# Batch tails as a stream of their own in a woven three-stage attention and expert kernel

## The chip, the cores and the metric

The kernel runs on one core of a Trainium2 chip. Its engines each run a program of their own and wait for one another by semaphores: PE multiplies matrices, DVE is VectorE, ACT is ScalarE, POOL is GpSimd, SP issues most of the transfers. The metric is the device time of one execution in microseconds (us), here the median of several runs.

## What is computed

The input is 4 images of 256 channels and 32 x 32 points, which become 4 batches of 1024 tokens. Cut to its core, the reference is:

```python
# 1. full attention (f), after a group norm over 32 groups of channels
q, k, v = hf @ wq.T + bq, hf @ wk.T + bk, hf @ wv.T + bv
x = x + (softmax(q @ k.T * C ** -0.5) @ v @ wo.T + bo)
# 2. local and global attention (m), on layer-normed tokens
scores = where(abs(pos - pos.T) > 16, -inf, ql @ kl.T * SCALE)       # 8 heads of 32
local = layer_norm(softmax(scores) @ vl)
summ = softmax(q_global_tokens @ kg.T * SCALE) @ vg                  # 16 global tokens
glob = layer_norm(softmax(qs @ key(summ).T * SCALE) @ value(summ))
t = t + concat(local, glob) @ out_w.T + out_b
# 3. experts on layer-normed tokens: the 2 best of 8 by gate
gate = layer_norm(t) @ Wg
for e in range(8):
    t = t + gw[:, e] * ((silu(x @ W[e]) * (x @ V[e])) @ W2[e])
```

All matrices of stages 1 and 3 are multiplied as a high and a low part (three products for one), which is why most PE work is in the helper at L706.

## The kernel before

**Streams.** Every engine's program for the two attention stages is written as generators, one for each stream, that give up control at the end of each step: `f` (full attention of one batch), `m` (local and global attention), `r` (routing). One string of letters, ORDER, put together from FIRST, TURN twice and LAST_TURN (L94 to L97), says in what order the steps of the streams follow each other, the same on all engines. Batch 0's full attention runs first by itself. Then `f` of batch 1 is woven with `m` of batch 0 (FIRST), `f` of 2 with `m` of 1 and `r` of 0 (TURN), `f` of 3 with `m` of 2 and `r` of 1 (TURN), and at last `m` of 3 with `r` of 2 and 3 (LAST_TURN). Each stage of the weave is one row of the table below.

**Names of the jobs.** In `f`: gm, gv are the group means and variances by a product with a constant matrix, gavg; g0, g1 and v0, v1 the folded queries and values; S0 to S7 the scores, T0 to T7 their transposes, O0 to O7 the outputs, X0 and X1 the transposes of the normed tokens. In `m`: s1 is the global tokens' scores (DVE takes their maximum, ACT the exponential), k, q, w the keys, queries and values, t1 and ax the summary, sm its projection, L0 to L15 the local score blocks, LT their transposes, LP the outputs of two blocks. Then the tail: a2 (scores of every token against the global ones), lt (local rows turned, for their statistics), a2t (weights turned), gl (global rows' squares), U0 to U7 (the output projection of 128 tokens each, which DVE scales and adds to `tb`: "combine"), and at last the statistics of the finished rows (`norm_last`), whose normed form ACT writes to `xr` and SP stores. In `r`: DVE chooses the two best gates, PE counts (rk), DVE enters the positions (`posi`, L1764), and POOL scatters 16 lists for a batch into a table in memory (L628).

**Slots.** Full attention has two PSUM tensors of its own (1024 numbers a row); the streams `m` and `r` share two more. The class Plan (from L108) gives each job its slot in the order of the string, and what must be drained before a slot is filled again, by semaphores that count jobs.

**POOL** (L562 to L695) has one queue for all of this: in a turn the scatters of one batch, the bias add of the next batch's rows (L594), the subtractions of the maxima (L581) and the norms (L586) of the local rows, in this order. In the last stage it also splits the first expert's weights into low parts (L609).

**SP** (L479 to L560) issues the loads in order: channels, tokens, the windows of values, row stores of each batch (`keep`, L520), the weights of expert e into `raw` (`load_raw`, L508).

**After the attention stages** the counts of the experts become a table of 71 tiles; each tile's rows are gathered from memory by the scattered lists (L661), multiplied with its expert's weights, and added to the output (L670).

Of the kernel before, what the change touches and what calls it, by code (L numbers as in the profile page):

```python
# [25 lines left out]
ALU = mybir.AluOpType  # L26
# [3 lines left out]
P = 128  # L30
B, C, N = 4, 256, 1024
CC = C // P
# [23 lines left out]
D = 8  # L56
# [4 lines left out]
def full_steps(b):  # L61

    steps = [["gm"], ["gv"], ["g0", "g1"], ["v0", "v1"], ["S0", "S1"]]
    for i in range(NT):
        steps += [[f"T{i}"], [f"S{i + 2}"] if i + 2 < NT else [], [f"O{i}"]]
    return steps + [["X0"], ["X1"]]


def mix_steps(b):

    extra = {0: ["kv"], 1: ["qk"], 2: ["vm"], 3: ["gg"], 11: ["a2_0"], 12: ["a2_1"], 13: ["lt0"]}
    steps = [["s1", "k0", "k1"], ["q0", "q1"], ["w0", "w1"], ["t1", "ax"], ["L0", "L1", "sm", "L2", "L3"]]
    for i in range(NB):
        steps.append([f"LT{i}"] + extra.get(i, []) + ([f"L{i + 4}"] if i + 4 < NB else []))
        if i % 2:
            steps.append([f"LP{i // 2}"])
    steps += [["a2t0", "gl0"], ["lt1", "a2t1", "gl1"]]
    n = NT // ROUTES[b]
    for j in range(ROUTES[b]):
        steps += [[f"U{t}", f"U{t + 1}"] for t in range(n * j, n * (j + 1), 2)] + [[]]  # L80
# [7 lines left out]

ROUTES = [1, 1, 1, 2]
STREAMS = {"f": full_steps, "m": mix_steps, "r": route_steps}  # L90
# [3 lines left out]
TAIL = 7  # L94
FIRST = "fmfmfmmmfmfmffmfmfmmfmfmfmffmmmfmmmmmmfmffmmffmffmfmfmfmmfmfffmff"
TURN = "mmrmffmfrrfmmfmffmfmmmmmmfmfmfmfmfmmmmmfmfmfmfmfmfmfmfmfffmmfmfffmfmff"
LAST_TURN = "mrmrmmrmmmmmmmmmmmmmmmmmmmmmmmmmmmmmmmrmmrrmmrrr"  # L97
ORDER = "f" * (5 + 3 * NT + 2) + FIRST + TURN + TURN + LAST_TURN

# [97 lines left out]
def build(nc, a, out):  # L197
# [4 lines left out]
    with top:  # L202
# [3 lines left out]
        def sb(name, shape, dt=F32, stack=top):  # L206
# [37 lines left out]
        xr = Vw[:, NB - NT:NB, :]  # L244
# [11 lines left out]
        a2T = shared4[:, LSN:LSN + LTN].rearrange("p (j t n) -> p j t n", j=2, t=4)  # L256
# [17 lines left out]
                          (("st", NT, [6]), ("mv", NT, [2]), ("vr", 2 * NT, []), ("nt", 2 * NT, []), ("rs", 2 * NT, []), ("nm", NT, [])))  # L274
                 for s in ("full", "mix", "last")}
# [94 lines left out]
        early_loaded = sem("early_loaded")  # L370
        late_loaded = sem("late_loaded")
# [4 lines left out]
        pre_dve = sem("pre_dve")  # L376
        held = sem("held")
# [6 lines left out]
        done_of = {"f": full_done, "m": mix_done, "r": route_done}  # L384
        drained_of = {("f", "A"): sem("full_act_drained"), ("f", "D"): sem("full_dve_drained"),
                      ("m", "A"): sem("mix_act_drained"), ("m", "D"): sem("mix_dve_drained"), ("r", "D"): sem("route_dve_drained")}
# [1609 lines left out]
```

## Time and profile before

| | us |
|---|---|
| median of 3 runs | 1534.14 (1526.49 to 1534.44) |
| profiled execution | 1526.19 |
| its span | 1524.4 |
| PE busy | 1358.0 (89%) |
| VectorE busy | 779.8 (51%) |
| GpSimd busy | 558.1 (37%) |
| ScalarE busy | 465.1 (31%) |
| experts, 821.10 to 1524.40 | 703.30 |

The span is the time from the first to the last event in the trace; times of rows are counted from its start. A share of busy time is a mean over stages of different kinds: up to 24.64 us constants are loaded and prepared, up to 116.40 batch 0's full attention runs alone, then the woven stages follow, and from 821.10 the experts.

### The profile page before, as it was taken

To read this page: it belongs to the slowest core of one execution; us is meant where nothing else is said; L and a number is where in the kernel's file an instruction comes from. 1 tells how busy PE (TensorE), PEld (TensorE's weight loads), DVE (VectorE), ACT (ScalarE), POOL (GpSimd) and SP (SyncE) were. 2 spreads that over 40 slices of the span, in tenths; PEclk is the share of its full clock that TensorE was granted. 3 is DMA by queue.
4 is the path that set the end of the run, shared out by engine and by line. 5 is a ranking of instruction groups with operands and counts; after the bars stand their busy time and mean duration, and the time that the engine had idled before them with its cause. 6 is when DMAs were issued, how large, how long until landed. Compare 5 with 4: busy or idle time off the path is not lost.

```text
span 1524.4 us, 27697 instructions
## 1 busy us (share of the span) xinstructions
PE 1358.0 (89%) x8416; PEld 1159.5 (76%) x8417; DVE 779.8 (51%) x2174; ACT 465.1 (31%) x902; POOL 558.1 (37%) x381
## 2 busy tenths in 40 slices
PE   5979999798997999888744999999889999999997
PEld 4865888577884788756633888888778888888886
DVE  4554677757787577745671333333323333333332
ACT  1323343233433243336511222222222222222222
POOL 1010330026300542036234622277678573832211
PEclk9999999999999999988966999999999999999999
DMA  7000200211001200041034321114332341121111
GB/s 201 1 28 4 65 2 1 80 41 34 1 25 59 45 25 1 3 143 36 1 64 103 109 35 29 28 23 112 97 108 67 74 111 32 23 34 28 28 15 18
DMA packets 69283, 73.72 MB, mean 48 GB/s; under 512 B 21185, under 2 KB 61505, under 8 KB 69153
## 3 DMA queue, kind: packets, MB, share of 16 engines
q1 hardware_dynamic: 43264, 53.66, 12.0%
q0 software_dynamic: 15680, 18.69, 7.6%
q10 hardware_dynamic: 10224, 0.08, 0.3%
q8 instruction: 44, 0.72, 0.2%
q14 instruction: 71, 0.57, 0.2%
HBM read 48.22 MB, written 18.30 MB: 44 GB/s over the span
## 4 chain that ended last, share of the span: by engine, by line
PE 47%; DVE 6%; POOL 4%; issue 3%; DMA 2%; POOLq 2%; ACT 1%; SPq 0%; ACTq 0%; DVEq 0%
PE ps L706 35%; PE ps L1117 3%; POOL WS L643 2%; PE ps L958 1%; PE ps L814 1%; PE ps L1094 1%; DMA out_tokens<-YB,YI 1%; POOLq L679 1%; DMA expert_lists<-ent,posi 1%; DMA raw<-in_W 1%; POOL WS L647 1%; PE ps L862 1%; PE ps L928 1%; PE ps L778 0%; POOL WS L609 0%
## 5 line engine op out<-in xcount | busy, mean ns | idle before, releaser
L706 PE MATMUL ps<-WS,XTh 128*128 x1136 | 390.0, 404 | 10.3 <-POOL WS L647 9.1
L1931 DVE TENSOR_TENSOR HB<-SA,ps 128x512 f32<-128x512 f32 x142 | 97.6, 687 | 398.6 <-ACT SA L1332 398.6
L706 PEld LDWEIGHTS ps<-WS,XTh 128*128 128x128 f32 x1136 | 215.7, 190 | 57.4 <-issue 11.8
L706 PE MATMUL ps<-WS,HTh 128*128 x1136 | 238.3, 293 | 0.3 <-issue 0.3
L706 PE MATMUL ps<-WS,XTl 128*128 x568 | 225.8, 398 | 0.0
L1332 ACT ACTIVATE SA<-ps 128x512 f32<-128x512 f32 x142 | 84.9, 598 | 433.9 <-PE ps L706 433.9
L670 POOL DMA_INDIRECT out_tokens<-YB,YI x71 | 113.3, 1595 | 204.0 <-DVE YB L1941 155.2
L706 PEld LDWEIGHTS ps<-WS,HTh 128*128 128x128 f32 x1136 | 185.2, 190 | 0.5 <-issue 0.5
L628 POOL DMA_INDIRECT expert_lists<-ent,posi x64 | 61.6, 963 | 277.6 <-DVE posi L1764 259.6
L706 PE MATMUL ps<-WS,HTl 128*128 x568 | 160.2, 282 | 0.0
L706 PEld LDWEIGHTS ps<-WS,XTl 128*128 128x128 f32 x568 | 108.2, 191 | 18.9
L661 POOL DMA_INDIRECT XB<-normed_rows,EN x71 | 69.7, 982 | 133.4 <-issue 60.5
L706 PEld LDWEIGHTS ps<-WS,HTl 128*128 128x128 f32 x568 | 108.3, 191 | 0.0
L647 POOL TENSOR_TENSOR WS<-raw,WS 128x2048 f32 x21 | 96.6, 4599 | 6.2 <-POOL WS L643 6.2
L1935 DVE TENSOR_TENSOR HTl<-ps,HTh 128x512 fp32r<-128x512 f32 x142 | 97.0, 683 | 0.9 <-ACT HTh L1336 0.9
L581 POOL TENSOR_TENSOR shared<-shared,lmx 128x384 f32<-128x384 f32 x48 | 39.4, 825 | 153.5 <-DVE lmx L1554 153.1
L643 POOL TENSOR_TENSOR WS<-raw,zeros 128x2048 f32 x21 | 82.2, 3916 | 17.3 <-SPq L555 10.0
L1117 PEld LDWEIGHTS ps<-ident,HB 128*128 128x128 f32 x568 | 71.4, 141 | 19.7 <-issue 0.4
L1117 PE MATMUL ps<-ident,HB 128*128 128x128 f32 x568 | 85.9, 274 | 0.0
L1336 ACT ACTIVATE HTh<-ps 128x512 fp32r<-128x512 f32 x142 | 84.3, 594 | 1.7 <-PE ps L1117 1.7
L586 POOL TENSOR_TENSOR shared<-shared,lrc 128x384 f32<-128x384 f32 x64 | 52.7, 826 | 62.7 <-DVE lrc L1561 62.7
L1191 ACT ACTIVATE xin<-ps,sms 128x1024 f32<-128x1024 f32 x32 | 35.7, 1115 | 115.4 <-issue 59.1
(312 smaller groups left out, 2558.8 us busy)
## 6 DMA issues: line engine op xcount, KB each, us to landing
raw<-in_W SPq DMA_DIRECT2D x16, 1024.0 KB, 10.2
raw<-in_V SPq DMA_DIRECT2D x8, 1024.0 KB, 8.4
Vw<-loT SPq DMA_DIRECT2D x8, 640.0 KB, 6.5
xin<-in_x SPq DMA_DIRECT2D x4, 1024.0 KB, 5.0
xb<-in_xtok SPq DMA_DIRECT2D x4, 1024.0 KB, 6.7
out_tokens<-tb SPq DMA_DIRECT2D x4, 1024.0 KB, 4.8
normed_rows<-Vw SPq DMA_DIRECT2D x4, 1024.0 KB, 7.0
EN<-expert_lists ACTq DMA_DIRECT2D x71, 1.0 KB, 1.7
```

The source lines that it names most:

```text
L586: pool.tensor_tensor(Ls[:, k], Ls[:, k], lrc[:, k].unsqueeze(2).to_broadcast([P, PAIRS, KB]), ALU.mult).then_inc(lp_ready, 1)
L628: pool.indirect_dma_start(out=lists, out_offset=bass.IndirectOffsetOnAxis(ap=posi[:, t, s:s + 1], axis=0), in_=ent[:, t, s, :].bitcast(I32 ...
L643: pool.tensor_tensor(to[0], raw[:, k, :], zeros[:, 0:1].to_broadcast([P, WSIZE]), ALU.add).then_inc(hi_ready, 1)
L647: pool.tensor_tensor(to[1], raw[:, k, :], to[0].bitcast(F32), ALU.subtract).then_inc(lo_ready, 1)
L661: pool.indirect_dma_start(out=XB[:, k, :], out_offset=None, in_=xs, in_offset=bass.IndirectOffsetOnAxis(ap=EN[:, k, 0:1], axis=0)).then_in ...
L670: pool.indirect_dma_start(out=out, out_offset=bass.IndirectOffsetOnAxis(ap=YI[:, k, :], axis=0), in_=YB[:, k, :], in_offset=None, compute_ ...
L706: mm = pe.matmul(to, left[l], right[r], start=(k == 0 and n == 0), stop=(k == last and n == 2))
L1117: mm = pe.transpose(bank_h[h][:, t * P:(t + 1) * P], HB[:, h, t * P:(t + 1) * P], ident[:, :])
L1332: act.activation(SA[:, h, :], psums[h][:, 0:512], ACT.Silu).then_inc(silu_done, 1)
L1336: act.activation(HTh[:, u, h], psums[2][:, 512 * h:512 * h + 512].rearrange("p (t n) -> p t n", t=4), ACT.Copy).then_inc(ht_hi, 1)
L1931: dve.tensor_tensor(HB[:, h, :], SA[:, h, :], psums[h][:, 512:1024], ALU.mult).then_inc(hb_done, 1)
L1935: dve.tensor_tensor(HTl[:, u, h], psums[2][:, 512 * h:512 * h + 512].rearrange("p (t n) -> p t n", t=4), HTh[:, u, h].bitcast(F32), ALU.su ...
```

## The change

Five things are changed, all before the expert stage.

1. Each product is a step of its own (g0 and g1, v0 and v1, S0 and S1, s1, k0, k1, q0, q1, w0, w1, t1, ax, and of a local row the transpose, the extra product and the next scores), so that a job of one stream can stand between two jobs of another.
2. The tails are a fourth stream, `t`, with semaphores of their own and the slots shared with `m` and `r`. For batch 3 the tail is two halves of four U jobs, each with its own a2, lt, a2t, gl, norm and row store; the first half is placed among the local rows. The turned weights (`a2T`) and `xr` move to parts of the tensor `Vw` whose values were used by then.
3. gavg has a semaphore of its own, and PE waits for all early constants only behind gm and gv.
4. ACT rounds the two folded weights (`M0h`, `Wovh`), where DVE did.
5. SP issues expert 1's weights ahead of batch 3's row stores.

```diff
-    steps = [["gm"], ["gv"], ["g0", "g1"], ["v0", "v1"], ["S0", "S1"]]
+    steps = [["gm"], ["gv"], ["g0"], ["g1"], ["v0"], ["v1"], ["S0"], ["S1"]]
...
+def finish_steps(b):
+
+    steps = []
+    for part in parts(b):
+        groups = range(part.start // 4, part.stop // 4)
+        steps += [[f"a2_{g}"] for g in groups] + [[f"lt{g}"] for g in groups] + [[name] for g in groups for name in (f"a2t{g}", f"gl{g}")]
+        steps += [[f"U{t}"] for t in part] + [[]]
+    return steps
...
-LAST_TURN = "mrmrmmrmmmmmmmmmmmmmmmmmmmmmmmmmmmmmmmrmmrrmmrrr"
+LAST_TURN = "ttmmmrtrmrmmmmmmmmmmmmmmmmmmmmmmmtmmmmmmmmtmmmtmmtmtttmmmtmmttrmmmmmtrtrttttttrrr"
...
-            sp.dma_start(gavg[:, :], a["gavg"]).then_inc(early_loaded, 16)
+            sp.dma_start(gavg[:, :], a["gavg"]).then_inc(gavg_loaded, 16)
...
+            sp.wait_ge(lo_ready, PARTS)
+            load_raw(1)
             keep(B - 1)
-            sp.sem_inc(raw_ready, PARTS)
-            for e in range(1, E):
+            sp.wait_ge(raw_loaded, 48 * 2)
+            sp.sem_inc(raw_ready, 2 * PARTS)
+            for e in range(2, E):
...
-            pe.wait_ge(early_loaded, 16 * EARLY)
-            steps = woven(f=full, m=mix, r=route)
-            upto(steps, 2)
-
+            steps = woven(f=full, m=mix, t=finish, r=route)
+            pe.wait_ge(gavg_loaded, 16)
+            upto(steps, 2)
+
+            pe.wait_ge(early_loaded, 16 * EARLY)
...
+            act.wait_ge(pre_mm, 1)
+            for ps, hi, by in ((psums[0], M0h, SC0), (psums[1], Wovh, 1.0)):
+                act.activation(hi[:, :, :], ps[:, :].rearrange("p (c n) -> p c n", c=CC)[:, :, 0:C], ACT.Copy, scale=by).then_inc(weights_rounded, 1)
...
             dve.wait_ge(pre_mm, 1)
-            for ps, hi, by in ((psums[0], M0h, SC0), (psums[1], Wovh, 1.0)):
-                ins = dve.tensor_scalar(hi[:, :, :], ps[:, :].rearrange("p (c n) -> p c n", c=CC)[:, :, 0:C], by, None, ALU.mult)
-            ins.then_inc(table_step, 1)
```

**PE, start of the first turn.** These are the jobs s1 (QK), k0 and k1 (lkT), gm (mv_gn), gv (gvv) and q (lqT). Before:

```order
L814 MATMUL ps<-xnT,QK 128x512 x4
L814 MATMUL ps<-xnT,lkT 128x512 x8
L722 MATMUL ps<-mv_gn,gavg 128x2
L726 MATMUL ps<-gvv,gavg 128x2
L814 MATMUL ps<-xnT,lqT 128x512 x8
```

The same jobs on PE in the changed kernel:

```order
L847 MATMUL ps<-xnT,QK 128x512 x4
L847 MATMUL ps<-xnT,lkT 128x512 x4
L754 MATMUL ps<-mv_gn,gavg 128x2
L847 MATMUL ps<-xnT,lkT 128x512 x4
L758 MATMUL ps<-gvv,gavg 128x2
L847 MATMUL ps<-xnT,lqT 128x512 x8
```

The group mean now stands between the two key products, and the group variance behind the second.

**VectorE, the same place.** In the rows of before the statistics of finished rows end (`rs_last`, `nm_last`), then comes the choice (`m` to `ohs`), then the maximum of s1 (`sms`), and what follows its exponential (`srec`):

```order
L1399 SCALAR_TENSOR_TENSOR rs_last<-nt_last,rs_last 128x8
L1407 SCALAR_TENSOR_TENSOR nm_last<-mv_last,rs_last 128x8
L1729 MAX m<-tb 128x8 x8
L1732 MAX_INDEX x<-m,tb 128x8 x8
L1734 TENSOR_TENSOR gd<-m 128x8
L1735 CAST xf<-x 128x16
L1737 TENSOR_TENSOR oh<-i,xf 128x8x8 x2
L1740 TENSOR_TENSOR ohs<-oh 128x64
L1523 TENSOR_TENSOR xsd<-vr_full,rs_full 128x8
L1525 TENSOR_REDUCE sms<-ps 128x1
L1527 RECIPROCAL srec<-ssum 128x1
```

VectorE in the changed kernel, from the same maximum (`st_gn` to `gvv` belong to the next batch's group norm, `mv_last` begins the statistics):

```order
L1604 TENSOR_TENSOR xsd<-vr_full,rs_full 128x8
L1606 TENSOR_REDUCE sms<-ps 128x1
L1509 BN_STATS st_gn<-xin 128x6 x4
L1512 BN_AGGR mv_gn<-st_gn 128x2 x2
L1515 COPY gme<-ps 128x2
L1517 TENSOR_TENSOR gme<-mv_gn,gme 128x2
L1518 TENSOR_TENSOR gvv<-gme 128x2
L1519 TENSOR_TENSOR gvv<-gvv,mv_gn 128x2
L1803 BN_AGGR mv_last<-st_last 128x2 x8
L1487 TENSOR_SCALAR vr_last<-mv_last 128x8
```

The maximum stands first, then the next group norm's means, then the statistics; the choice follows later, behind `srec`.

**PE, local rows of batch 3.** LT is `ident,shared`, LP `shared,Vw`, lt `ident,loT`, a2t `ident,a`, gl `GR`, U `outT,loT` with `OG`. Before, the tail begins behind the last LP:

```order
L958 MATMUL ps<-shared,Vw 128x128 x8
L968 MATMUL ps<-ident,a 128x128 x4
L975 MATMUL ps<-GR,shared 128x128 x4
L918 MATMUL ps<-ident,loT 128x128 x8
L968 MATMUL ps<-ident,a 128x128 x4
L975 MATMUL ps<-GR,shared 128x128 x4
L984 MATMUL ps<-outT,loT 128x264 x2
L985 MATMUL ps<-OG,shared 128x264
```

PE in the changed kernel, from LP3 to U0, with the local scores (`kT,shared`) of rows 12 and 13 between:

```order
L978 MATMUL ps<-shared,Vw 128x128 x8
L1000 MATMUL ps<-ident,loT 128x128 x8
L961 MATMUL ps<-ident,shared 96x128 x4
L898 MATMUL ps<-kT,shared 128x96 x4
L961 MATMUL ps<-ident,shared 96x128 x4
L1017 MATMUL ps<-ident,a 128x128 x4
L898 MATMUL ps<-kT,shared 128x96 x4
L978 MATMUL ps<-shared,Vw 128x128 x8
L1025 MATMUL ps<-GR,Vw 128x128 x4
L961 MATMUL ps<-ident,shared 96x128 x4
L1033 MATMUL ps<-outT,loT 128x264 x2
L1034 MATMUL ps<-OG,Vw 128x264
```

The first half's tail now stands between local rows 8 and 15 instead of behind them.

**SP, end of the attention stages.** `tb` and `Vw` to `out_tokens` and `normed_rows` are batch 3's row stores, `raw` is expert 1. Before:

```order
L523 DMA out_tokens<-tb 128x8x256
L524 DMA normed_rows<-Vw 128x8x256
L510 DMA raw<-in_W 128x2x1024
L510 DMA raw<-in_V 128x2x1024
L510 DMA raw<-in_W 128x8x256
```

SP in the changed kernel:

```order
L527 DMA raw<-in_W 128x2x1024
L527 DMA raw<-in_V 128x2x1024
L527 DMA raw<-in_W 128x8x256
L542 DMA out_tokens<-tb 128x4x256
L543 DMA normed_rows<-Vw 128x4x256
L542 DMA out_tokens<-tb 128x4x256
L543 DMA normed_rows<-Vw 128x4x256
```

The three weight transfers stand ahead of the stores, which are now two for each half.

## Rows read from the trace of the kernel before

**Rows 1.** Busy time by stage: length, each engine, granted clock, DMA share, GB/s.

```profile
core 0: us, PE busy (x) PEld busy (x) DVE busy (x) ACT busy (x) POOL busy (x), PEclk, DMA share, GB/s
116.40:288.87 172.47, 157.69 (x1043) 131.37 (x1043) 114.13 (x296) 60.36 (x98) 30.41 (x33) 0.99 0.09 22
288.87:469.95 181.08, 162.34 (x1047) 135.71 (x1048) 130.47 (x378) 64.50 (x107) 50.27 (x50) 0.95 0.12 33
650.67:696.41 45.74, 35.35 (x157) 22.86 (x157) 22.22 (x102) 22.67 (x45) 20.87 (x19) 0.90 0.44 127
696.41:792.15 95.74, 67.94 (x456) 56.99 (x456) 63.91 (x257) 40.60 (x150) 33.61 (x29) 0.86 0.04 9
821.10:1524.40 703.30, 684.98 (x4116) 599.17 (x4116) 251.58 (x565) 182.83 (x355) 351.83 (x181) 0.99 0.25 54
```

**Rows 2.** Timeline of VectorE, first turn: start, duration, what, [idle before <- releaser].

```profile
290.93 0.64 DVE L1699 BATCH_NORM_AGGREGATE mv_last<-st_last 128x2 f32<-128x6 f32 x8
...
297.38 1.22 DVE L1525 TENSOR_REDUCE sms<-ps 128x1 f32<-128x1024 f32 x1
...
322.06 1.28 DVE L1455 SCALAR_TENSOR_TENSOR gTl<-ps,cols,gTh 128x1024 fp32r<-128x1024 f32 x1 [1.51 <-ACT gTh L1179]
...
327.15 0.18 DVE L1764 CAST posi<-posf 128x16 int32<-128x16 f32 x1
```

**Rows 3.** Timeline of PE, first turn.

```profile
292.37 3.60 PE L814 MATMUL ps<-xnT,lkT 128*128 128x512 f32 x8
299.95 6.24 PE L814 MATMUL ps<-xnT,lkT 128*128 128x512 f32 x8 [3.98 <-ACT shared L1229]
...
357.38 0.60 PE L943 MATMUL ps<-ident,shared 128*96 128x128 f32 x4
```

**Rows 4.** Timeline of GpSimd, first turn (first of 16 scatters, and the bias add).

```profile
328.29 1.15 POOL L628 DMA_INDIRECT expert_lists<-ent,posi  x1 [82.20 <-DVE posi L1764]
...
348.42 4.53 POOL L594 TENSOR_TENSOR tb<-xb,outb 128x2048 f32<-128x2048 f32 x1
```

**Rows 5.** Timelines of PE and of VectorE at the start.

```profile
11.98 0.58 PE L722 MATMUL ps<-mv_gn,gavg 128*128 128x2 f32 x2 [11.98 <-DMA ob<-in_bo]
...
24.64 0.50 PE L706 MATMUL ps<-hTh,M0h 128*128 128x512 f32 x1 [2.97 <-DVE Wovl L1802]
...
21.70 0.69 DVE L1796 TENSOR_SCALAR M0h<-ps 128x512 fp32r<-128x512 f32 x1 [0.43 <-PE ps L1025]
```

**Rows 6.** Waits of PE over the span: us in total, times, longest.

```profile
PE ps L814 <- ACT shared L1229: 7.8, 2, 4.0
PE ps L862 <- DVE suT L1568: 6.9, 4, 1.7
...
PE ps L862 <- ACT shared L1272: 4.6, 4, 1.7
...
PE ps L975 <- ACT shared L1286: 3.8, 3, 1.3
```

**Rows 7.** Timeline of PE, ScalarE and GpSimd, front of batch 3.

```profile
655.52 0.66 PE L1005 MATMUL ps<-ohs,tri 128*128 128x64 f32 x2 [4.85 <-DVE ohs L1740]
...
658.64 4.04 ACT L1295 ACTIVATE Vw<-tb,nm_last,rs_last 128x256 f32<-128x256 f32 x8 [12.59 <-DVEq L1702]
...
669.77 1.00 POOL L628 DMA_INDIRECT expert_lists<-ent,posi  x1 [62.11 <-DVE posi L1764]
...
696.41 0.84 PE L943 MATMUL ps<-ident,shared 128*96 128x128 f32 x3 [2.62 <-POOL shared L586]
```

**Rows 8.** Timeline of VectorE, from the last local rows to the last positions.

```profile
751.14 0.84 DVE L1654 COPY loT<-ps 32x256 f32<-32x256 f32 x2
...
791.98 0.17 DVE L1764 CAST posi<-posf 128x8 int32<-128x8 f32 x1
```

**Rows 9.** Chain that ended last, before the experts: start, us, what.

```profile
801.79 11.02 DMA expert_lists<-ent,posi
```

**Rows 10.** DMA issues, median us to landing: 500 to 535 us, then 785 to 822.

```profile
expert_lists<-ent,posi POOLq DMA_INDIRECT x16, 3.7
...
raw<-in_W SPq DMA_DIRECT2D x2, 1024.0 KB, 20.2
```

More of the change, by code:

```diff
@@ L595, in mix @@
                 yield
-                for i in range(4):
-                    sub(i)
+                yield
+                sub(0)
+                sub(1)
+                yield
+                yield
+                sub(2)
+                sub(3)
                 norm(0)
@@ L601, in mix @@
                 for i in range(NB):
+                    for _ in range(1 + (i < 4) if i + 4 < NB else 0):
+                        yield
                     if i + 4 < NB:
@@ L614, in mix, with finish @@
                         yield
-                for _ in range(len(mix_steps(b)) - len(mix_steps(0)) + TAIL):
+            def finish(b):
+                for _ in finish_steps(b):
                     yield
@@ L1601, in value_maps, with finish, take, now @@
                     dve.tensor_copy(GR[:, :], ps[:, 512:512 + HG]).then_inc(drained, 1)
+                local_max(0)
+                local_max(1)
+                yield
+                token_values()
+                yield
+                local_max(2)
+                local_max(3)
+                local_sum(0)
+                local_sum(1)
+                yield
+                between = {0: token_projections, 1: token_scores_map, 2: value_means, 3: value_maps}
+                for i in range(NB):
+                    if i + 4 < NB:
+                        yield
+                    if i in between:
+                        between[i]()
+                        yield
+                    if i + 4 < NB:
+                        local_max(i + 4)
+                    if i + 2 < NB:
+                        local_sum(i + 2)
+                    yield
+                    if i % 2:
+                        ps = take(f"LP{i // 2}")
+                        for h in (0, 1):
+                            ins = dve.tensor_copy(local_rows(i // 2, h), head_block(ps, h))
+                        ins.then_inc(drained, 1)
+                        yield
+            def finish(b):
+                link = finish_link
+                small = norms["mix"]
+                st, mv, vr, nt, rs, nm = small
+                drained = drained_of["t", "D"]
+                def take(name):
+                    dve.wait_ge(finish_done, PLAN.done("t", b, name))
+                    return slot("t", b, name)
+                def now(e, name):
+                    dve.wait_ge(drained_of["t", e], PLAN.drained("t", b, e, name))
                 def global_max(j):
@@ L1692, in combine @@
                     ins = dve.bn_stats(last[0][:, t, :], tb[:, t, 0:C])
-                    if t % (NT // ROUTES[b]) == NT // ROUTES[b] - 1:
+                    if t + 1 in (part.stop for part in parts(b)):
                         link(ins, hold=True)
@@ L1784, in route @@
                     yield
-            steps = woven(f=full, m=mix, r=route)
+            steps = woven(f=full, m=mix, t=finish, r=route)
             next(steps)
```

321 lines of the change are left out of this document (175 added, 146 removed).

## The prediction

> **What bounds the kernel now.** I read the table of stages first, then the waits of the matrix engine (PE), and then, where a wait ended, the timelines of the engine that released it. The table [rows 1] says which stages can give anything at all. The expert stage is 703 us long and PE is busy for 685 of them; the change leaves its instructions as they are, so it stays at 703. What the change touches lies before 821 us: a first stage where the full attention of batch 1 is woven into the local attention of batch 0 (172.47 us, PE busy 157.69), two turns of the same kind (the first 181.08, PE busy 162.34, VectorE busy 130.47, granted clock 0.95), the front of batch 3 (45.74, PE 35.35), and its local rows with the tail (95.74, PE only 67.94, VectorE 63.91). So PE idles 15 to 19 us in each woven stage and 38 us after 650.67; all gain has to come out of these. VectorE is busy for seven tenths of a turn and limits how much of it can come back.
>
> In a turn two chains set the time. The first is at its start. The row statistics and the top-2 choice of the batch before stand on VectorE from 290.93 to 297.38, and only behind them the maximum of the new score row [rows 2]; the exponential behind that holds a PSUM slot, and k1 waits 3.98 us for it and then runs 6.24 us where k0 took 3.60 [rows 3]. The second goes through GpSimd: the positions are ready at 327.15 [rows 2], 16 scatters start at 328.29, the bias add of 4.53 stands behind them at 348.42 [rows 4], then the local rows' subtractions, and only then PE can turn the first local row, at 357.38 [rows 3]. From positions to that turn are 30.2 us of GpSimd's queue, which the change leaves in the same order. A turn is therefore shorter by as much as the positions come earlier, until PE itself is full.
>
> **The change, part by part.** *Start.* PE's first matmul waited 12 us for the last of all early constants [rows 5]; now for its own constant alone. VectorE still waits for all early constants, one step later, before it casts the biases, so most of these 12 us stay: both group reductions now lie ahead of these constants instead of behind them, by which I estimate the chain to scale and shift 1.5 us shorter. Rounding M0h and Wovh moves to ScalarE (two VectorE roundings from 21.70 at 0.69 [rows 5]); beside VectorE's other two small operations they cost about one 0.69 instead of two. Together -2; bounds 0 and -4, the 2.97 for which PE waited at 24.64 plus 1.
>
> *First woven stage.* With each product its own step, full-attention work stands between dependent local steps. The waits in question come once a stage [rows 6]: 1.7 for the summary's transpose (6.9 in four), 1.15 for L4's slot (4.6 in four), 1.27 for the turned weights (3.8 in three). All three get cover here: -4. Bounds: -8 if other short waits go too, and -1 if finer steps only move them.
>
> *First turn.* Statistics and choice now stand behind s1, k0, gm, k1 on VectorE, so the 3.98 of waiting and the 2.64 of slow k1 go (6.6), and the positions are entered between the two roundings of g instead of behind both (the second is 1.28 and waits 1.51 [rows 2], 2.8). Positions come 9.4 earlier and so does the first local row. Behind it L4's 1.15 and the turned weights' 1.27 are covered. Against that stand new waits: the last full-attention output now has its transposed weights queued on VectorE behind the statistics and norm of the tail, and U3 follows combine 2; I price both together at 1.5, the size of the like waits in [rows 6]. -9.4 - 2.4 + 1.5 = -10.3. Bounds: 0 (the new waits eat all), -18.7 (all of PE's idle time in the turn).
>
> *Second turn.* The wait of k1 is there again (7.8 in two, 3.8 here [rows 6]), and I leave out the slow clock: -3.8 - 2.8 - 2.4 + 1.5 = -7.5, same bounds.
>
> *Front of batch 3.* PE waits 4.85 at 655.52 for the choice [rows 7]; s1, k0 and k1 now stand in this gap. But the wait isn't what ends the stage: GpSimd's scatters start at 669.77, and PE waits 2.62 for GpSimd at 696.41 [rows 7]. Scatters need positions, these need the gates, and the gates come behind the eight row writes of 4.04 on ScalarE [rows 7], which in the new order stand behind the score row's exponential. I get the positions 1 us later, so +1; bounds -4.85 and +4. A wait takes the place of the one removed.
>
> *Local rows and tail of batch 3.* From the last copy of local rows at 751.14 to the last positions at 791.98 VectorE runs one chain, 40.8 us nearly without a hole [rows 8]. Now the first half of that (statistics, norm, four combines, statistics, choice) goes into the loop of local rows. About a third, 14 us, leaves the tail; a full half does not, since parts of the halves overlapped already. Of the 54.7 us before 751.14 VectorE is busy at most 63.9 - 40.8 = 23 [rows 1, 8], so 14 have room, but each local row needs VectorE twice between GpSimd and ScalarE, and each displaced row delays PE. I take half: -7. Bounds: -14 (all hidden) and +2 (nothing hidden, new slot waits).
>
> *Row stores and scatters.* In the chain that ended last one scatter's landing alone is 11.02 us [rows 9]. In that stretch SP has 2 MB of row stores and 3 MB of expert 1's weights in flight, landing after 20 us; another batch's scatters land in 3.7 [rows 10]. Now the weights go out as soon as GpSimd is through with expert 0, in a stage whose DMA engines are 0.04 busy [rows 1], and half of the stores go earlier: the last scatter meets 1 MB. 11.02 - 3.7 = -7.3; bounds 0 and -8.
>
> Here the Trainium skill speaks against me: by its page "DMA: Bandwidth & Descriptors", section "Queues, rings and completion order", each DMA engine takes turns between queue rows a packet at a time, so scatters in GpSimd's own queue would hardly wait for SP's bulk loads. By it this term would be near 0 and the forecast 7 higher. The trace disagrees so far (11.02 beside the loads, 3.7 elsewhere), but has no run in which only the loads are missing.
>
> A second rule against finer steps: "TensorE: Matmul & The Clock Gate", section "A second HAM failure mode: psum-queue depth-cycling", says that small idle times between groups that cycle through PSUM make the clock fall back and cost throughput. What this trace has is a slow product after a wait of 3.98 and a granted clock of 0.95 over a turn full of waits around 1 us [rows 1, 3]; by the rule the woven stages would come out near rival 2.
>
> Sum: -2 - 4 - 10.3 - 7.5 + 1 - 7 - 7.3 = -37. The profiled execution took 1526.19 us (span 1524.4); minus 37 is 1489. It agrees with the fastest of the three runs (1526.49); the other two lie at 1534, so the median, 1534.14, stands 8 above what I sum from. I forecast at the profile's level, rounded up: 1490.
>
> **Rivals.** *1. PE's gaps nearly all close.* Fine steps leave PE nothing to wait for in the woven stages, whose limit then is PE's busy time: -14.8 - 2 x 18.7, with start, front, tail and landing as above (-15): -67, at most; with four fifths of the gaps -57, 1469. For it: VectorE has 50 us of room in a turn. Against: the GpSimd chain of 30 us is untouched.
>
> *2. The tail's VectorE chain takes over.* Between two turns everything waits for statistics, norm and eight combines on VectorE; what is gained at the start of a turn is waited for at its end, and half the terms of the woven stages and the last loop are lost: -37 + 14 = -23, or with nothing left of both turns' gains -37 + 18 + 7 = -12: 1503 to 1514. For it: that chain's 41 us nearly without a hole. Against: in a turn only the end has it.
>
> *3. The early load doesn't do what it is to do:* the scatter lands late for another reason (eight in a row behind each other, or the stores). Then -37 + 7 = -30: 1496.
>
> *4. Slower: finishing jobs hold the slots of the local rows.* The four streams' local, finishing and routing jobs share two PSUM slots. A batch has 16 finishing jobs, now spread one by one between local and full jobs; each keeps its slot until VectorE comes to it, and the next local job waits. At 1.7 us each (the longest of the like [rows 6]), 64 jobs cost at most 109. From 22 of them on the gain is gone, from 27 on it shows as slower; with half, 32 x 1.7 = 54 - 37 = +17, 1543. For it: finishing jobs drain on the engine that is busiest after PE. Against: in the old order they shared the same two slots, and PE's waits there were short [rows 6].
>
> **How the numbers follow.** Forecast 0.45 (range of its own 1478 to 1502), rival 1 0.12, rival 2 0.20, rival 3 0.13, rival 4 0.10. Its own range is two terms off by half of their bounds (the turns' 9, the tail's 7, the front's 4), to either side. Range 1466 to 1522: it leaves out rival 4 and the outer part of 1, with some of 2. About 0.5% (7.7 us) is what a measurement of this kernel can tell from no change. Faster is all of the forecast, 1 and 3, and 0.15 of 2's 0.20: 0.85; same 0.07 (the rest of 2 and a mild 4); slower 0.08.
>
> **What would show it.** Right: k1 behind k0 without a wait; scatters of batch 0 about 30 us after s1 instead of 39.4 and the first local row's turn 30 behind their positions; the last scatter's landing near 4; last stage's loop longer by some 7 and its tail near 27. Wrong: waits of local scores on a slot held by a finishing job, VectorE over nine tenths at a turn's end, a landing that stays at 11, or an expert stage that isn't 703.

## The result, and the profile after

The changed kernel takes 1514.25 us (median of 4 runs, 1508.00 to 1515.66); beside it the kernel before took 1532.31 (4 runs, 1526.49 to 1534.44). The ratio is 0.9887, 95% interval 0.9862 to 0.9913: 18 us faster, where 44 were forecast (1534.14 to 1490). The profiled execution took 1508.0 (span 1506.2), again 18.2 under that of before. So the two traces can be compared stage by stage, cut at the same instructions as [rows 1].

Busy time by stage of the changed kernel, columns as in [rows 1]:

```profile
core 0: us, PE busy (x) PEld busy (x) DVE busy (x) ACT busy (x) POOL busy (x), PEclk, DMA share, GB/s
113.60:284.44 170.84, 157.99 (x1043) 132.54 (x1044) 114.27 (x295) 60.21 (x98) 30.42 (x33) 0.98 0.09 22
284.44:457.63 173.19, 157.66 (x1049) 131.76 (x1049) 127.77 (x379) 64.24 (x107) 50.30 (x50) 0.99 0.12 34
631.89:677.55 45.66, 33.33 (x158) 21.77 (x157) 22.55 (x103) 22.45 (x45) 20.79 (x19) 0.91 0.43 114
677.55:781.10 103.55, 76.16 (x456) 64.23 (x456) 67.17 (x269) 41.20 (x150) 33.63 (x29) 0.76 0.15 50
803.21:1506.20 702.99, 683.87 (x4116) 597.87 (x4116) 251.61 (x565) 183.02 (x355) 351.81 (x181) 0.99 0.24 54
```

The stage of local rows and tail is cut once more, where the last local rows are copied (751.14 before, 751.52 after). First the kernel before, then the changed one:

```profile
696.41:751.14 54.73, 47.43 (x372) 40.95 (x372) 32.46 (x87) 34.86 (x139) 25.91 (x21) 0.93 0.00 1
751.14:791.98 40.84, 20.52 (x84) 16.04 (x84) 31.27 (x170) 5.75 (x12) 7.70 (x8) 0.76 0.09 18
```

```profile
677.55:751.52 73.97, 61.76 (x404) 52.67 (x404) 45.42 (x155) 36.75 (x141) 25.93 (x21) 0.82 0.17 58
751.52:781.09 29.57, 14.40 (x52) 11.56 (x52) 21.75 (x115) 4.46 (x10) 7.71 (x8) 0.62 0.10 31
```

| stage | before | after | difference | forecast term |
|---|---|---|---|---|
| start, to s1 of batch 0 | 116.24 | 113.60 | -2.6 | -2 |
| first woven stage | 172.63 | 170.84 | -1.8 | -4 |
| first turn | 181.31 | 173.19 | -8.1 | -10.3 |
| second turn | 180.49 | 174.28 | -6.2 | -7.5 |
| front of batch 3 | 45.74 | 45.64 | -0.1 | +1 |
| local rows of batch 3 ("loop") | 54.73 | 73.97 | +19.2 | +7 |
| tail of batch 3 | 40.84 | 29.57 | -11.3 | -14 |
| last positions to first expert product | 29.12 | 22.12 | -7.0 | -7.3 |
| experts | 703.30 | 702.99 | -0.3 | 0 |

(Stage ends are the starts or ends of single instructions, so lengths differ from the windows by up to 0.2.) The differences add up to -18.2. All rows but one come within 3 us of the forecast. The exception is the loop: it was to lose 7 to the tail's half put into it and lost 19, so loop and tail together are 8.0 longer instead of 7 shorter.

What a local row meets there is seen on VectorE and the engines that wait for it. Timeline of the changed kernel inside the loop (start, duration, what, [idle before <- releaser]), and the busy times of the stretch, columns as above:

```profile
724.11 0.29 DVE L1766 CUSTOM_DVE_ANT_0 a<-ps,a 128x128 f32<-128x128 f32 x1
...
727.98 0.49 DVE L1790 SCALAR_TENSOR_TENSOR tb<-ps,rs_mix,tb 128x264 f32<-128x264 f32 x1
...
732.48 0.54 DVE L1636 TENSOR_TENSOR shared<-ps,band 128x384 f32<-128x384 f32 x1
732.73 0.59 ACT L1334 ACTIVATE shared<-ps 96x512 f32<-96x512 f32 x1 [5.89 <-PE ps L961]
733.77 0.83 POOL L609 TENSOR_TENSOR shared<-shared,lrc 128x384 f32<-128x384 f32 x1 [10.53 <-DVE lrc L1647]
```

```profile
724.11:732.48 8.37, 6.21 (x34) 4.56 (x34) 7.27 (x34) 2.02 (x9) 0.00 (x0) 1.00 0.00 0
```

From 724.11 to 732.48 VectorE works for the tail's first half alone (squares of the global rows, the joint norm, three of its four combines) and is busy for 7.27 of these 8.37 us. The next local row's band add (L1636) stands behind all of it. GpSimd has idled 10.53 us when that row's reciprocal comes, and ScalarE 5.89 when PE turns a row for it.

### The profile page after: what moved, and what is told of

Read it like the earlier page. It is cut to its first block, busy times and chain, and to the rows that moved or that the text cites. A ratio compares the mean times of both kernels' runs of the same rounds, so it can differ in the third digit from the quotient of the medians.

```text
span 1506.2 us, 27710 instructions
## 1 busy us (share of the span) xinstructions
PE 1356.3 (90%) x8416; PEld 1159.2 (77%) x8417; DVE 776.7 (52%) x2185; ACT 466.1 (31%) x904; POOL 558.2 (37%) x381
## 4 chain that ended last, share of the span: by engine, by line
PE 66%; DVE 11%; POOL 7%; issue 5%; ACT 3%; DMA 2%; POOLq 2%; DVEq 0%; SPq 0%; ACTq 0%
PE ps L738 40%; PE ps L1176 3%; POOL expert_lists L661 3%; PE ps L978 3%; PE ps L847 2%; PE ps L811 2%; PE ps L812 2%; POOL WS L675 2%; PE ps L815 2%; PE ps L800 1%; PE ps L898 1%; PE ps L961 1%; PE ps L1153 1%; PE ps L1010 1%; POOL tb L617 1%
## 5 line engine op out<-in xcount | busy, mean ns | idle before, releaser
L604 POOL TENSOR_TENSOR shared<-shared,lmx 128x384 f32<-128x384 f32 x48 | 39.4, 827 | 152.3 <-DVE lmx L1640 152.0
L978 PE MATMUL ps<-shared,Vw 96*128 96x128 f32 x512 | 69.0, 290 | 6.5 <-ACT shared L1334 2.7
```

The lines of the kernel that those rows point to most:

```text
L978: mm = pe.matmul(ps[:, 512 * u + P * r:512 * u + P * (r + 1)], Vw[0:KB, i - 1 + u, c * P:(c + 1) * P], LTs[:, (i - 1 + u) % 2, r, :], star ...
```

## The experiments

The first theory after the result was that the tail's first half holds PSUM slots of the local rows (rival 4, in the last loop alone; theory B below). The others: VectorE's inserted work delays each local row (theory A, in run 9 theory D); the half-split itself costs work; PE falls to its slower clock (theory C).

How far one trace of this loop can be trusted is seen where its order of steps is that of the changed kernel: it takes 73.97 us there, 73.39 in run 2, 75.16 in run 3 and 72.33 in run 10, at granted clocks of 0.82, 0.83, 0.80 and 0.84. In the kernel before and in runs 4 and 11, with the old order, it takes 54.73, 54.89 and 54.74. So a difference under 3 us between two traces of the new order shows nothing by itself.

**1. The tail joint again.** In `finish_steps` and the three generators that answer to it, both halves share one set of heads behind the last local rows, and the string loses its early `t`s:

```diff
-LAST_TURN = "ttmmmrtrmrmmmmmmmmmmmmmmmmmmmmmmmmtmmmmmmmmtmmmtmmtmtttmmmtmmttrmmmmmtrtrttttttrrr"
+LAST_TURN = "ttmmmrtrmrmmmmmmmmmmmmmmmmmmmmmmmmmmmmmmmmmmmmmmmmtmmmtmtmmmmtttttttttrtttrrtttrrr"
...
-                            norm_both(part)
+                        norm_both(range(NT))
```

> The changed kernel with one part undone: batch 3's tail is again one set of statistics and one norm behind the last local rows, with only the U jobs, the row store and the routing in two halves. In the changed kernel the local rows of batch 3 take 74.0 us from the first row's turn to the last copy of local rows (54.7 before) and the tail from there to the last positions 29.6 (40.8 before), together 7.9 more than before. Theory A (VectorE's queue: the first half's tail work stands in order between the local rows, and each row behind it waits for all of it): local rows back to 54 to 57, tail 40 to 43, 6 to 9 us shorter than the changed kernel. Theory B (finishing jobs hold the two PSUM slots): the same here. Theory C (the lower granted clock, 0.80 to 0.88 in that loop against 1.00 before, is the cause and comes from elsewhere): the loop stays above 65.

Measured: 1513.58, ratio 0.9886 (0.9844 to 0.9927). The loop falls to 57.35, the tail grows to 43.91; together 101.26 against the change's 103.5. Most of the loop's loss comes with the tail's half and goes with it. But the sum stays 5.7 above before, where 6 to 9 us less than the change were expected, and the run ends where the change did.

**2. Slots of their own for batch 3's tail.** Its jobs take the two PSUM tensors of the full attention, which is over by then:

```diff
-            group = placed["f" if s == "f" else "m"]
+            own = s == "f" or (s == "t" and b == B - 1)
+            group = placed["f" if own else "m"]
```

> The changed kernel with batch 3's finishing jobs in the two PSUM tensors of full attention, which are idle by then, so that they take no slot from the local rows. Theory A (VectorE's queue): local rows of batch 3 still take 71 to 75 us, time within 3 us of the changed kernel. Theory B (slots): the loop falls below 64 and the kernel gets 8 to 15 us shorter.

Measured: 1511.31, ratio 0.9887 (0.9867 to 0.9908). Loop of this kernel:

```profile
678.52:751.91 73.39, 60.37 (x404) 52.45 (x404) 45.40 (x155) 36.71 (x141) 25.93 (x21) 0.83 0.17 58
```

73.39 against 73.97, where theory B asked for less than 64: it falls.

**3. Expert 1's weights behind the stores again, all else as changed:**

```diff
+            keep(B - 1)
             load_raw(1)
-            keep(B - 1)
```

> The changed kernel with expert 1's weights issued behind batch 3's row stores again. If these loads are what delays the last scatter: its landing goes from 4 back to 9 to 11 us, PE's wait for the first gather from 13.7 to 20 or 21, the time 6 to 8 us up. If not (the queues take turns, and it was the stores of 2 MB at the end): landing near 4, time within 2 us of the changed kernel.

**4. The kernel before with only the weights moved ahead:**

```diff
+            sp.wait_ge(lo_ready, PARTS)
+            load_raw(1)
...
-            for e in range(1, E):
+            for e in range(2, E):
```

> The kernel before with one part of the change alone: expert 1's weights are issued as soon as GpSimd is through with expert 0, ahead of batch 3's row stores, which stay 2 MB in one piece. If the loads delay the scatter: its landing falls from 11 to 4 or 5 us, the time is 6 to 7 us shorter than before. If the stores do: landing stays at 9 to 11, no change in time.

Measured: the third 1513.56, ratio 0.9894 (0.9873 to 0.9916); the fourth 1522.62, ratio 0.9958 (0.9943 to 0.9973). The chain that ended last, the last scatter's landing (start, us): the changed kernel, then the third run, then the fourth:

```profile
790.90 4.02 DMA expert_lists<-ent,posi
```

```profile
796.51 4.60 DMA expert_lists<-ent,posi
```

```profile
804.56 4.25 DMA expert_lists<-ent,posi
```

Moving the loads alone takes the landing of 11.02 [rows 9] to 4.25, and the stretch from the last positions to the first expert product from 29.12 to 22.49. That is 6.6 of the 7.0 the change gained there. But the third run lands in 4.60 without that move. Half of its 2 MB of stores are gone early, and the other 4 MB (1 MB of stores, 3 MB of weights) are through ahead of the last scatter: the weights, issued from 784.06 us on, take 8.8 us to land, and the last scatter starts at 796.51. So in the changed kernel the place of the weights is not needed for this gain, and the gain is not to be counted twice.

**5. The tail of batch 3 in the exact order of before, the rest of the change kept.** The generators' heads and the last string are those of before, with `t` in place of the old tail steps:

```diff
+    if b == B - 1:
+        heads = [["a2_0"], ["a2_1"], ["lt0"], [], [], ["a2t0"], ["gl0"], ["lt1"], ["a2t1"], ["gl1"]]
...
+LAST_TURN = "ttmmmrtrmrmmmmmmmmmmmmmmmmmmmmmmmmmmmmmmmmmmmmmmmmtmmmtmtmmtmtmtttttttttrtttrrtttrrr"
```

> The changed kernel with batch 3's tail in the old order word for word: statistics of the second half and the second softmax norm stand as before (in the run before this one they had slipped behind the last local rows, which left 101.3 us from the first row's turn to the last positions, against 95.6 before and 103.5 in the changed kernel). If the whole of the 7.9 us comes from how this tail is ordered: 95.5 to 97 us here, 6 to 8 us less than the changed kernel. If 4 us or more remain (99 or above), something outside the tail's order, such as the colder clock behind PE's wait of 8.6 us, makes them.

Measured: 1507.14 (1506.77 to 1508.26), ratio 0.9853 (0.9817 to 0.9888). Loop and tail of this kernel:

```profile
679.11:738.39 59.28, 52.79 (x372) 45.99 (x372) 32.64 (x86) 34.98 (x139) 25.88 (x21) 0.83 0.15 54
738.39:779.13 40.74, 20.96 (x84) 16.32 (x84) 31.10 (x169) 5.75 (x12) 7.71 (x8) 0.78 0.17 44
```

This run splits the loop's +19.2. From before to here VectorE's work is the same (32.46 and 32.64), the clock falls from 0.93 to 0.83, PE's busy time for the same 372 matmuls rises by 5.4, and the loop by 4.6. From here to the changed kernel the clock stays (0.83 and 0.82), VectorE has 12.8 more, and the loop is 14.7 longer, while the tail is 11.2 shorter. So the split itself costs 3.5, and 4.6 are lost with the old order too, with a slower PE. VectorE's work isn't all that the split puts into the loop: PE has 32 matmuls more there, and is busy 9.0 longer. Inside the block shown above PE is not what ends last, though; its third output projection waits for a combine on VectorE:

```profile
729.06 1.16 PE L1033 MATMUL ps<-outT,loT 128*128 128x264 f32 x4 [1.02 <-DVE tb L1792]
```

**6 to 9. VectorE's work or PE's clock?** Run 6 takes the three Newton rounds out of the two norms of the first half of batch 3 (18 small instructions of VectorE in the loop), so those rows are normed only roughly; run 7 keeps PE busy with eight more transposes behind each local row's own; run 9 does both.

```diff
-                    rsqrt(link, (None, None, vr[:, :, lo:hi], nt[:, :, lo:hi], rs[:, :, lo:hi], None))
+                    rsqrt(link, (None, None, vr[:, :, lo:hi], nt[:, :, lo:hi], rs[:, :, lo:hi], None), 0 if b == B - 1 and lo == 0 else NEWTON)
...
+WARM = 8
...
+                    if b == B - 1:
+                        for _ in range(WARM):
+                            pe.transpose(psums[0][:, 0:P], ident[:, :], ident[:, :])
```

> The changed kernel, but the two norms of the first half of batch 3 leave out their three refining steps (18 small VectorE instructions, about 3.6 us; these rows are then normed only roughly). If local rows wait in line behind VectorE's finishing work, the stretch from the first row's turn to the last copy of local rows gets shorter nearly one for one: 74.0 to 70.5 or 71. If VectorE's work is hidden and the clock or the slots set that stretch: less than 1.5 shorter.

> The changed kernel with 8 more transposes of a constant on PE behind each of batch 3's 16 local rows, into a PSUM tensor that nothing else uses by then. If the lower granted clock (0.76 from the first row's turn to the end of the tail, 0.86 before) is the cause of the longer stretch: the clock rises and the stretch falls below 70 us although PE has some 16 us more to do. If the clock only follows from the waits: the stretch stays at 73 to 80.

> The shortened norms (18 small VectorE instructions left out in the first half of batch 3, whose rows are then normed only roughly) together with the 8 extra transposes behind each local row, which held the granted clock at 0.95 in the local rows of batch 3 (71.5 us from the first row's turn to the last copy). Alone, the shortened norms saved only 1.35 us of 74.0, but in that run PE had slow stretches at another place. Theory D (VectorE's finishing work makes the rows wait one for one, and the clock takes or gives some us on top): with the clock held, the 3.6 us show: 67.5 to 68.5. If VectorE's work is hidden: 70.5 or above.

Measured in one execution each: 1509.62, 1510.95, 1508.49. Loops of run 6, run 7 and run 9:

```profile
680.66:753.28 72.62, 63.28 (x404) 54.35 (x404) 42.44 (x136) 36.84 (x140) 25.97 (x21) 0.79 0.17 59
```

```profile
683.28:754.79 71.51, 66.33 (x532) 60.07 (x532) 45.52 (x154) 36.97 (x141) 25.98 (x21) 0.95 0.17 60
```

```profile
683.92:752.19 68.27, 64.51 (x532) 58.44 (x532) 42.46 (x137) 36.89 (x141) 26.04 (x21) 0.98 0.18 63
```

By the mark set beforehand (less than 1.5 us shorter) run 6 spoke against theory A: 3.0 of VectorE's work less, the loop 1.35 shorter. But that is within the spread of this loop, and the clock is lower too (0.79 against 0.82). Run 9 against run 7 comes out as theory D forecast: 3.1 of VectorE's work less, the loop 3.2 shorter. This pair is single traces as well, and the clock isn't quite the same in both (0.95 and 0.98, PE busy 1.8 less); at run 5's rate (4.6 us of loop for 5.4 of PE's busy time) some 1.5 of the 3.2 could be the clock's, by estimate. So the pair supports the theory, without showing that it is one for one. Run 7 against the changed kernel shows the clock's part: 128 more transposes on PE, and the loop is no longer (71.51, where 72.3 to 75.2 stand above), at 0.95 instead of 0.82.

**8. Batch 2's scatters spread among batch 3's local rows,** since PE now waits 8.60 for GpSimd's norm of the first local row at the loop's start (2.62 in [rows 7]), which stands behind 16 scatters in GpSimd's queue:

```diff
+SPREAD = [2, 0, 1, 0, 1, 0, 1, 2, 2, 2, 2, 2, 1, 0, 0, 0]
...
+                        for _ in range(SPREAD[i]):
+                            scatter(B - 2, *late.pop(0))
```

> The changed kernel, but GpSimd issues batch 2's 16 scatters between the local rows of batch 3 and not ahead of them. Front of batch 3: by my reading GpSimd's scatters alone make PE wait 8.6 us for the first row's turn; then the front falls from 45.6 to 37 or 38. The local rows may take up to 4 us longer, since GpSimd stands in their chain: in sum 4 to 8 us less than the changed kernel. Rival: the first row then waits for something else in the same place (ScalarE's exponentials, the bias add): front falls by less than 3.

Measured: 1511.91, ratio 0.9873 (0.9835 to 0.9912), not to be told from the change. PE's first local row, changed kernel and then this run:

```profile
677.55 1.06 PE L961 MATMUL ps<-ident,shared 128*96 128x128 f32 x4 [8.60 <-POOL shared L609]
```

```profile
680.44 1.06 PE L972 MATMUL ps<-ident,shared 128*96 128x128 f32 x4 [2.62 <-POOL shared L617]
```

The front falls from 45.64 to 39.65, as the wait does; the loop takes 4.4 of these 6.0 back (78.39, clock 0.77). Front, loop and tail together are 2.9 shorter, where 4 to 8 were expected.

**10. The turns with the statistics ahead of s1's maximum again:**

```diff
-TURN = "ttmmfmtfmmrfrrfmfmmfmmfmfmffmmfmmmmmmmmmmmmmfmmfmmmfmmmmmmfmmmftmfmfmmmtmfmffmfmftmfmfttffttfftftfftfttftt"
+TURN = "tttrmmfmfmmfrrfmfmmfmmfmfmffmmfmmmmmmmmmmmmmfmmfmmmfmmmmmmfmmmftmfmfmmmtmfmffmfmftmfmfttffttfftftfftfttftt"
```

> The changed kernel, but in both turns the finished rows' statistics and the choice stand on VectorE ahead of the score row's maximum again. My term for this place: k1's wait of 3.9 us in each turn is back, in the first also a slow k1; each turn 4 to 8 us longer, together 8 to 14. Rival (the gain of the turns comes from the finer interleaving further on): together less than 4 longer.

Measured: 1525.81, ratio 0.9971 (0.9952 to 0.9990). The turns take 180.58 and 180.78, against 173.19 and 174.28. PE at the first turn's start in this kernel:

```profile
297.87 0.56 PE L754 MATMUL ps<-mv_gn,gavg 128*128 128x2 f32 x2 [5.54 <-DVE mv_gn L1512]
298.29 5.47 PE L847 MATMUL ps<-xnT,lkT 128*128 128x512 f32 x8
```

Moving these two steps costs 7.4 and 6.5 us, against the turns' gains of 8.1 and 6.2. The wait that comes back stands at gm here, between k0 and k1, and k1 behind it runs 5.47.

**11. The kernel before with batch 3's row stores in halves only:**

```diff
-                sp.wait_ge(xr_ready, (b + 1) * NT)
+                n = NT // ROUTES[b]
+                for j in range(ROUTES[b]):
+                    at = slice(n * j, n * (j + 1))
+                    sp.wait_ge(xr_ready, b * NT + n * (j + 1))
```

> The kernel before with one thing changed: batch 3's row stores in two halves, each as soon as its rows are normed; expert 1's weights stay behind them. In the changed kernel the weights' place made no difference (last scatter's landing 4.6 us with the weights late), in the kernel before it made all of it (11.0 to 4.3). If the scatters only wait while SP's bulk transfers are in flight, and 4 MB get through in time where 5 MB don't: landing 4 to 6 us here too. If the loads alone do it: 9 or above.

Measured in one execution: 1527.58. The last landing takes 6.93, between the two marks (4 to 6 for stores and loads together, 9 or above for the loads alone), and the stretch behind the last positions 25.16, 4.0 less than before.

```profile
807.08 6.93 DMA expert_lists<-ent,posi
```

As in run 3, 4 MB are issued some 13 us ahead of the last scatter, but here the weights take 14.0 us to land instead of 8.8 and are still in flight when it starts. Why they are slower here, no run shows.

**12. The change without what cost time:** runs 5 and 8 together, with three extra transposes behind each local row's own instead of eight.

> All that helped, together: the changed kernel with batch 3's tail in the old order, batch 2's scatters spread between the local rows of batch 3, and 3 extra transposes behind each of these rows to hold the clock. Front 45.6 to about 39.7, local rows from 74.0 to 55 to 58, tail 40.7: 136 to 138.5 for front, rows and tail together, where the changed kernel has 149.2 and the kernel before 141.3. So 10 to 13 us less than the changed kernel, 27 to 31 less than before.

Measured: 1502.42 (1499.68 to 1506.65), ratio to before 0.9827 (0.9800 to 0.9853), whose interval lies below the change's. Front, loop and tail of this kernel:

```profile
636.80:676.45 39.65, 33.30 (x156) 21.74 (x157) 22.52 (x103) 22.45 (x45) 5.50 (x3) 0.99 0.46 133
676.45:736.89 60.44, 55.01 (x420) 49.70 (x420) 32.79 (x87) 35.03 (x138) 42.12 (x37) 0.87 0.16 53
736.89:776.47 39.58, 19.24 (x84) 14.72 (x84) 31.06 (x169) 5.81 (x13) 7.69 (x8) 0.80 0.19 45
```

Together 139.7, against 149.2 in the changed kernel and 141.3 before (136 to 138.5 were expected; the loop missed its 55 to 58). It is the fastest of all versions run here. Which of its three parts gives how much beyond run 5 was not measured apart.

## Why the prediction was wrong, point by point

**Local rows and tail of batch 3: the step that failed.** Forecast -7, with +2 as its worst bound; measured +8.0. The tail's part was near (11.3 shorter where 14 were taken). What failed is the sentence that of VectorE's idle time in the loop "14 have room", and the half of it that was taken as hidden.

The room was already misread: "at most 63.9 - 40.8 = 23" takes away the tail's length where its busy time belongs. The tail is no chain "nearly without a hole" (VectorE is busy for 31.27 of its 40.84 us), and the loop of before has 32.46 of VectorE's work in 54.73, so 22 us of idle time and not 32.

That would still be more than 14, but it is not free to use. A local row passes VectorE, ScalarE, VectorE, GpSimd, PE, ScalarE, PE and VectorE one after the other; VectorE idles because it is one link of that chain. Work put ahead of a row's link delays the chain: 14.7 us for 12.8 of work (changed kernel and run 5, at the same clock), with the block at 724.11 as the place where this can be seen, and runs 9 and 7 in support. The forecast hid half of 14; nearly nothing was hidden. Of the 15 us between forecast and measurement 10.5 are the split's (+3.5 instead of -7).

The other 4.6 were not in the forecast at all: slower PE in the loop, which comes with the tail in its old order too (run 5). That the loop waits because finishing jobs hold slots of the local rows, as rival 4 has it, is excluded by run 2.

**The clock in that loop.** Two products of the same form in the changed kernel's loop, each for two local rows:

```profile
702.29 2.05 PE L978 MATMUL ps<-shared,Vw 96*128 96x128 f32 x16
...
709.35 3.78 PE L978 MATMUL ps<-shared,Vw 96*128 96x128 f32 x16
```

The granted clock is 1.00 during the first and 0.50 during the second: the higher (2.4 GHz) and the lower (1.2 GHz) of two levels. Before, all eight ran at 1.95 to 2.05. Where the clock falls is seen in the loops of before and of run 5, which hold the same 372 matmuls:

```profile
696.41:704.40 7.99, 7.96 (x39) 7.28 (x40) 2.66 (x11) 3.56 (x15) 1.47 (x2) 0.50 0.00 0
704.40:751.14 46.74, 39.47 (x335) 33.67 (x334) 29.80 (x76) 31.30 (x125) 24.44 (x19) 1.00 0.01 1
```

```profile
679.11:688.40 9.29, 9.26 (x44) 8.34 (x44) 2.66 (x11) 4.13 (x18) 1.45 (x2) 0.50 0.00 0
688.40:711.00 22.60, 19.29 (x167) 16.35 (x167) 13.42 (x35) 15.56 (x64) 18.52 (x12) 0.98 0.00 1
711.00:723.00 12.00, 11.09 (x64) 9.92 (x62) 4.42 (x11) 8.31 (x38) 3.43 (x5) 0.59 0.74 264
723.00:738.39 15.39, 13.15 (x105) 11.38 (x104) 12.14 (x29) 6.99 (x21) 2.48 (x3) 0.99 0.01 2
```

Both start at the lower level behind PE's wait for GpSimd, for 8.0 and 9.3 us. Run 5 then falls once more, in the middle of its loop. Up to there PE is busy for 85% of the stretch in run 5 and for 84% in the kernel before, and its waits just ahead of the fall (0.59, 0.32, 0.59 and 0.73 us) stand in the kernel before too, without a fall.

The DMA traffic of this second stretch is expert 1's weights, which the change loads inside the loop. They don't explain it: the kernel before with the loads in its loop (run 4) keeps its time and clock, and the changed kernel without them (run 3) keeps the loss.

```profile
699.00:753.89 54.89, 47.61 (x372) 41.12 (x372) 32.47 (x86) 34.86 (x138) 25.90 (x21) 0.92 0.17 58
```

```profile
682.84:758.00 75.16, 63.46 (x404) 54.44 (x404) 45.39 (x155) 36.91 (x141) 25.93 (x21) 0.80 0.05 15
```

The rule weighed in the prediction (the Trainium skill, "TensorE: Matmul & The Clock Gate", section "A second HAM failure mode: psum-queue depth-cycling": small idle times between groups that cycle through PSUM make the clock fall back) has the direction of this loop's loss. It is not borne out as its cause: in run 5 PE idles 6.5 us of the loop, less than the 7.3 before, and the clock is lower. In the turns PE's idle time fell (18.7 to 15.5 us in the first) and the clock rose from 0.95 to 0.99. The forecast had no term for the clock in this loop.

**First and second turn: right at their start, 2.2 and 1.3 too large.** k1 follows k0 without a wait, and 3.60 and 3.68 stand where 3.60 and, after 3.98 of waiting, 6.24 stood [rows 3]. Of the first turn's 8.1 us, 4.9 are a shorter busy time of PE (162.57 to 157.66, at a clock of 0.99 instead of 0.95) and 3.2 less idle time; of the second's 6.2, 1.5 and 4.7. The scatters start 30.8 us after s1 (forecast 30, before 39.4). Run 10 shows that this one placement is nearly the whole gain. The foreseen new waits came to 2.49 (U3 for combine 2) and 1.66 (the last full-attention output for its weights), 4.15 in all where 1.5 were priced. Another wait stood in no term. PE and GpSimd in the changed kernel's first turn:

```profile
287.95 3.60 PE L847 MATMUL ps<-xnT,lkT 128*128 128x512 f32 x8
292.54 3.68 PE L847 MATMUL ps<-xnT,lkT 128*128 128x512 f32 x8
...
342.43 0.79 PE L738 MATMUL ps<-hTh,gTh 128*128 128x512 f32 x1 [3.48 <-ACT xin L1250]
...
346.66 0.60 PE L961 MATMUL ps<-ident,shared 128*96 128x128 f32 x4
...
448.93 1.16 PE L1033 MATMUL ps<-outT,loT 128*128 128x264 f32 x4 [2.49 <-DVE tb L1792]
```

```profile
315.27 1.15 POOL L661 DMA_INDIRECT expert_lists<-ent,posi  x1 [79.74 <-DVE posi L1875]
...
343.02 1.60 POOL L609 TENSOR_TENSOR shared<-shared,lrc 128x384 f32<-128x384 f32 x2
```

GpSimd has the first two local rows ready at 344.62; counted from the turn's start that is 8.6 earlier than before, as the positions are (9.4 were forecast). But PE is then still at scores products that had waited 3.48 us for ScalarE's exponentials, and turns the row at 346.66, only 6.3 earlier. GpSimd's queue, which the prediction made the limit of a turn, is there no longer what ends last.

**Start and first woven stage.** The start gained 2.6 where 2 were forecast. The first stage gained 1.8 of 4: the three waits named went, and two of their kind came, one of 2.0 and one of 1.6 us. Waits of PE over the changed kernel's span (us, times, longest); the first row is mostly the wait of the turns, the other two lie in the first stage:

```profile
PE ps L738 <- ACT xin L1250: 8.4, 3, 3.5
...
PE ps L1025 <- DVE gvar L1766: 2.0, 1, 2.0
...
PE ps L1000 <- ACT loT L1343: 1.6, 1, 1.6
```

That was the mild bound of this term ("finer steps only move them").

**Front of batch 3.** Right: s1, k0 and k1 filled PE's gap at the choice and the stage stayed as long (-0.1 against +1), since GpSimd's scatters end it; counted from the stage's start they begin 1.1 later than before, as forecast, and a wait of 1.17 that GpSimd had behind them is gone. What PE saved there it waits for at the first local row, 8.60 instead of 2.62.

**Row stores and scatters.** Right in size (-7.0 against -7.3), with a reason too many: in the kernel before the early weights alone give 6.6 of it (run 4) and halved stores alone 4.0 (run 11), and in the changed kernel it stays when the weights go out late again (run 3: landing 4.60). Rival 3 falls. The rule weighed against this term (the Trainium skill, "DMA: Bandwidth & Descriptors", section "Queues, rings and completion order": each DMA engine takes turns between queue rows a packet at a time) was taken to mean that the scatter would hardly wait for SP's transfers. The runs disagree with that: the landing takes 11.02 with 5 MB of SP's behind one another, 6.93 with the first half of the stores gone earlier, 4.25 with the loads gone.

**The sum and the level.** Of the 19 us between the sum (-37) and the measured -18, loop and tail make 15, the first stage 2.2, the turns 3.5, and the other terms give back 2. The other 6 us of the miss are the level: the forecast was set at the profiled execution's 1526.19, and the medians of both kernels lie 6 to 8 above their profiled runs.

**Rivals.** Rival 2's time, 1503 to 1514, is the nearest, and its engine is right in part: VectorE's finishing work takes back some of what is gained. Its place is not: it was to spoil the turns' ends, and these kept 14.3 of 17.8; the loss is in the last loop. Rival 1 (gaps nearly all closed) is far off: PE still idles 15.5 us in the first turn. Rival 4 has the direction of the loop's loss, but not its cause (run 2).

**What stays open.** Why PE's clock in the last loop falls a second time with the loop's old order (run 5) and not in the kernel before. The wait of 8.60 ahead of the loop doesn't explain it by itself: the second fall lies some 30 us behind it, and in run 8, where the wait is 2.62, the clock is 0.77 (there the scatters in the loop are new too). How much of the split's 14.7 is PE's added work and not VectorE's was not measured apart either.

## What to carry to other kernels

An engine's idle time may be filled only if it isn't a link in a chain that sets the stage: ask of a stage, before work is moved into it, whether the engine idles because it has nothing to do or because it waits for its turn in the same chain. In the second case count the moved work in full and as a loss. And where two edits are aimed at the same wait, sum them once.

## What the runs showed of the hardware

Extra work need not lengthen a stage: with 128 added transposes on PE the last loop's granted clock was 0.95 instead of 0.82, and the loop took 71.5 us instead of 74.0, with PE busy for 66.3 instead of 61.8 (one trace each).

The clock can differ between two executions in a stretch whose instructions are the same. Batch 0's full attention ends at 113.60 in the changed kernel (1508.0 us) and at 117.50 in run 3 (1514.48), 3.9 of the 6.5 us between the two. PE pauses in both from 76 to 81 us; then, first the changed kernel and then run 3:

```profile
81.00:89.00 8.00, 8.00 (x58) 7.46 (x58) 4.13 (x10) 2.23 (x3) 0.00 (x0) 1.00 0.00 0
```

```profile
81.00:89.00 8.00, 8.00 (x43) 7.93 (x42) 1.76 (x4) 1.21 (x2) 0.00 (x0) 0.57 0.00 0
```

PE is busy throughout in both, but at a granted clock of 0.57 it gets through 43 matmuls where it does 58 at 1.00. So differences of a few us between single executions of this kernel are read stage by stage, not from the totals.
